# Three-row interleave of the stacked heads, and another order of first loads and products in a four-layer graph kernel

### Which function is being tuned?

```python
def _L0_gnn_ref(x, adjacency, W_q, b_q, W_k, b_k, W_v, b_v, w_g, b_g):
    Q = (x @ W_q + b_q).reshape(B, N, H, hd)      # B 8, N 1024, H 8, hd 32
    K = (x @ W_k + b_k).reshape(B, N, H, hd)
    V = (x @ W_v + b_v).reshape(B, N, H, hd)
    scores = jnp.einsum('bihd,bjhd->bhij', Q, K) / jnp.sqrt(jnp.float32(hd))
    a = x @ w_g[:D]
    c = x @ w_g[D:]
    soul_bias = a[:, :, None] + c[:, None, :] + b_g
    scores = scores + (soul_bias + jnp.log(adjacency + EPS))[:, None, :, :]
    attn = jax.nn.softmax(scores, axis=-1)
    out = jnp.einsum('bhij,bjhd->bihd', attn, V).reshape(B, N, D)
    return out + x
# second layer: single-head graph attention, masked, LeakyReLU, softmax
# third layer: layernorm, 8-head attention with adjacency bias and gate, output product, gelu feed-forward
# fourth layer: 8-head attention with log(adjacency), output product, residual, layernorm
x = _L0_gnn_ref(...)
x = _L1_gnn_ref(...)
x = _L2_gnn_ref(...)
x = _L3_gnn_ref(...)
return x
```

### Which lines change?

The stacking DMAs write rows r, r + 3, r + 6, ... of the 96 in place of a block of 32; both q_cat and k_cat are laid out so. The vector rows are loaded ahead of the stacks. The soul rows of q are issued on SP, ahead of the second adjacency load, and only those of k stay on POOL. Two of the four V pieces are made before the first scores, the other two at steps 0 and 1, the late q pieces at steps 7 and 11 in place of 4 and 5, and the piece called kw at step 15 in place of 10. The fp16 copy of x lies in w_up, so POOL waits for the second late q piece before it writes the first chunk of w_up, and the turning DMAs of unit 4 no longer wait for it.

```diff
--- before.py
+++ after.py
@@ -120,7 +120,8 @@
            {6: 0, 14: 1, 22: 2, 30: 3, 38: 4, 46: 5}]
 
 
-FIRST_PIECES = {0: ("V", 0), 1: ("V", 1), 2: ("V", 2), 3: ("V", 3), 4: ("Q", 0), 5: ("Q", 1), 10: ("kw", 0)}
+FIRST_V = 2
+FIRST_PIECES = {0: ("V", 2), 1: ("V", 3), 7: ("Q", 0), 11: ("Q", 1), 15: ("kw", 0)}
 
 
 def turned_owner(a, u):
@@ -133,9 +134,8 @@
     ring = Ring(3)
 
     def attention(a):
-        if a:
-            for i in range(V_PIECES):
-                ring.add((a, "V", i), "dve")
+        for i in range(V_PIECES if a else FIRST_V):
+            ring.add((a, "V", i), "dve")
         for s in range(LAST_STEP + 1):
             u = s - LAG
             if 0 <= u < UNITS and not by_dma(a, u):
@@ -305,7 +305,7 @@
 
     flat = pt[:, :, :, :, :].rearrange("p a b c d -> p (a b c d)")
     xT = flat[:, 0:DC * N].bitcast(F16).rearrange("p (s c n) -> p s c n", s=2, c=DC)
-    xT_first = flat[:, 4096:4096 + DC * N].bitcast(F16).rearrange("p (s c n) -> p s c n", s=2, c=DC)
+    xT_first = w_up
     late_q = w_down[:, 0].rearrange("p f n -> p (f n)").rearrange("p (s g n) -> p s g n", s=2, g=2)
     soul = flat[:, 0:N].bitcast(F16).rearrange("p (s n) -> p s n", s=2)
     normed = flat[:, 2048:4096].rearrange("p (t d) -> p t d", t=NT)
@@ -351,7 +351,7 @@
     cols_in, rows_in, x_in, fc_in, w_o_in = (sem("cols_in"), sem("rows_in"), sem("x_in"), sem("fc_in"), sem("w_o_in"))
     x_cols_in, w_first_in = [sem(f"x_cols_in{i}") for i in range(DC + 1)], [sem(f"w_first_in{i}") for i in range(3)]
     first_hi, first_lo, v_lo_w = sem("first_hi"), sem("first_lo"), sem("v_lo_w")
-    p_ones, soul_in, a_q_hi = sem("p_ones"), sem("soul_in"), sem("a_q_hi")
+    p_ones, soul_in, soul_q_in, a_q_hi = sem("p_ones"), sem("soul_in"), sem("soul_q_in"), sem("a_q_hi")
     id_zero, id_ready, consts = sem("id_zero"), sem("id_ready"), sem("consts")
     late_in = [sem(f"late_in{i}") for i in range(LATE_SLOTS)]
     late_own, late_split = sem("late_own"), sem("late_split")
@@ -421,10 +421,9 @@
             sp.wait_ge(pe_pv, pvs_before[a] + group - 1)
         elif u == 0 and a == 0:
             sp.wait_ge(soul_in, SOUL_DMAS)
+            sp.wait_ge(soul_q_in, SOUL_DMAS)
         elif u == 0:
             sp.wait_ge(pe_turn, turn.filled((a, "V", V_PIECES - 1)))
-        elif (a, u) == (0, 4):
-            sp.wait_ge(pe_turn, turn.filled((0, "Q", 1)))
         elif u == 8:
             for g, dmas in enumerate(CAT_DMAS):
                 if a or g < 2:
@@ -459,7 +458,7 @@
     PART_ROWS = ((0, 0, 1), (0, 1, 0))
     ROWS = len(PART_ROWS[0]) * HD
     CAT_DMAS = (9, 6, 6)
-    SOUL_ROWS, SOUL_DMAS = 4, 4 * 16
+    SOUL_ROWS, SOUL_DMAS = 4, 2 * 16
     SBQ_DONE, WG_DONE, KW_DONE = 5, 9, 9 + DC
 
     def sp_stack(sp, layer, w, g, halves):
@@ -467,7 +466,7 @@
         sp.wait_ge(v_lo, max(dense.lo_done[layer, "qk", QK[layer].index((g, w, h))] for h in halves))
         n = slice(halves[0] * HALF, (halves[-1] + 1) * HALF)
         for r, part in enumerate(PART_ROWS[w]):
-            sp.dma_start((q_cat, k_cat)[w][32 * r:32 * r + 32, HG * g:HG * g + HG, n], parts[:, w, part, g, n]
+            sp.dma_start((q_cat, k_cat)[w][r:ROWS:3, HG * g:HG * g + HG, n], parts[:, w, part, g, n]
                          ).then_inc(cat_in[2 if (w, halves) == (0, (1,)) else g], 16)
 
     def sp_stack_first(sp, layer):
@@ -486,7 +485,7 @@
 
         sp.wait_ge(turn_free["dve"], turn.nth[turn.index[0, "Q", g]])
         for r, part in enumerate(PART_ROWS[0]):
-            sp.dma_start(q_cat[32 * r:32 * r + 32, HG * g:HG * g + HG, HALF:N], late_q[:, part, g, :]
+            sp.dma_start(q_cat[r:ROWS:3, HG * g:HG * g + HG, HALF:N], late_q[:, part, g, :]
                          ).then_inc(cat_in[2], 16)
 
     def pool_soul_rows(pool):
@@ -494,8 +493,14 @@
         pool.wait_ge(v_lo, dense.lo_done["soul", 1])
         for part in range(2):
             pool.dma_start(k_cat[ROWS + part:ROWS + part + 1, :, :], soul[0:H, part, :]).then_inc(soul_in, 16)
-            pool.dma_start(q_cat[ROWS + 2 + part:ROWS + 3 + part, :, :], soul[P // 2:P // 2 + H, part, :]
-                           ).then_inc(soul_in, 16)
+
+    def sp_soul_rows(sp):
+
+        sp.wait_ge(p_ones, 2)
+        sp.wait_ge(v_lo, dense.lo_done["soul", 1])
+        for part in range(2):
+            sp.dma_start(q_cat[ROWS + 2 + part:ROWS + 3 + part, :, :], soul[P // 2:P // 2 + H, part, :]
+                         ).then_inc(soul_q_in, 16)
 
     def pe_bank(pe, ring, key):
 
@@ -668,10 +673,11 @@
             sp.dma_start(x_cols[:, 1], t["x_cols"][:, 1]).then_inc(x_cols_in[DC], 16)
             sp.dma_start(w_first[:, 2], t["w_first"][:, 2]).then_inc(w_first_in[2], 16)
             sp_load_adj(sp, 0)
+            sp.dma_start(first_rows, t["rows"][0:FIRST_ROWS].partition_broadcast(P)).then_inc(rows_in, 16)
             sp_stack(sp, 0, 0, 0, (0,))
             sp_stack(sp, 0, 1, 0, (0,))
             sp_stack(sp, 0, 1, 0, (1,))
-            sp.dma_start(first_rows, t["rows"][0:FIRST_ROWS].partition_broadcast(P)).then_inc(rows_in, 16)
+            sp_soul_rows(sp)
             sp_load_adj(sp, 1)
             sp_stack(sp, 0, 0, 1, (0,))
             sp_stack(sp, 0, 1, 1, (0, 1))
@@ -689,7 +695,7 @@
                 sp_turn_unit(sp, 0, u)
                 if u == 0:
                     sp_load_adj(sp, 3)
-                if u == 4:
+                if u == 8:
                     for g in range(2):
                         sp_stack_late_q(sp, g)
                     sp.dma_start(x_sb[:, :, :], t["x_rows"]).then_inc(x_in, 16)
@@ -755,6 +761,8 @@
                     src = staged[:, i % LATE_SLOTS, :]
                     hi, lo = (late_part(name, k, part) for part in range(2))
 
+                    if (name, k) == ("up", 0):
+                        pool.wait_ge(pe_turn, turn.filled((0, "Q", 1)))
                     if (name, k) == ("down", 0):
                         pool.wait_ge(cat_in[2], 16 * CAT_DMAS[2])
                     if i == LATE_ENDS["qkv1"]:
@@ -938,6 +946,7 @@
                 if u == 0:
                     if a == 0:
                         pe.wait_ge(soul_in, SOUL_DMAS)
+                        pe.wait_ge(soul_q_in, SOUL_DMAS)
 
                     pe.wait_ge(v_lo, dense.lo_done[STACK[a], "qk", 7 if a else FIRST_QK - 1])
                 rows = ROWS if a else ROWS + SOUL_ROWS
@@ -1002,8 +1011,6 @@
                     if a == 0 and s in FIRST_PIECES:
                         kind, i = FIRST_PIECES[s]
                         if kind == "V":
-                            if i == 0:
-                                pe.wait_ge(v_lo_w, 1)
                             pe_v(pe, 0, i)
                         elif kind == "Q":
                             late_q_product(i)
@@ -1123,6 +1130,9 @@
             layer0_qk((2,))
             soul_product(1)
             layer0_qk((3, 4, 5))
+            pe.wait_ge(v_lo_w, 1)
+            for i in range(FIRST_V):
+                pe_v(pe, 0, i)
 
 
             attention(0, {HALF_FREE - 1: lambda: layer1_turn_x(0), OUT_TURNED: lambda: k_product(0)})
@@ -1335,7 +1345,7 @@
                 act.activation(late_q[:, 0, g, :], bank_tr[:, turn.bank((0, "Q", g)), :], ACT.Identity,
                                bias=col("sbq0", g)).then_inc(a_q_hi, 1)
 
-            attention(0, {4: lambda: take_late_q(0), 5: lambda: take_late_q(1),
+            attention(0, {7: lambda: take_late_q(0), 11: lambda: take_late_q(1),
                           HALF_FREE: lambda: act_take_xT(act, dense, 1, 0), OUT_TURNED: lambda: take_k(0)})
 
             act_take_xT(act, dense, 1, 1)
@@ -1488,8 +1498,8 @@
                                   row.to_broadcast([P, 2, D]), ALU.add).then_inc(turn_free["dve"], 1)
 
             def attention(a, meanwhile):
-                if a:
-                    take_v(a, 0)
+                for i in range(1 if a else FIRST_V):
+                    take_v(a, i)
                 for s in range(LAST_STEP + 1):
                     if s < UNITS:
                         biased(a, s)
@@ -1659,7 +1669,7 @@
             split_soul(1)
             dve_split_qk(dve, dense, 0, (3, 4, 5))
 
-            attention(0, {6: spread_kw, 12: k_offset,
+            attention(0, {6: spread_kw, 9: k_offset,
                           HALF_FREE: lambda: dve_split_xT(dve, dense, 1, 0)})
 
             dve_split_xT(dve, dense, 1, 1)
```

### Where does the old version spend its time?

The page is one execution under the profiler, slowest core; times in us unless marked ns, Lnnn a source line. Parts: engine busy times, 40 slices in busy tenths (PEclk is TensorE's granted clock), DMA queues, the critical chain, the costliest instruction groups (busy, mean ns, idle before and its releaser), DMA issues.

```text
span 569.6 us, 11654 instructions; the slowest of 8 cores (565.3 to 569.6 us)
## 1 busy us (share of the span) xinstructions
PE 517.7 (91%) x4378; PEld 350.0 (61%) x4378; DVE 466.2 (82%) x886; ACT 425.8 (75%) x734; POOL 303.6 (53%) x215
## 2 busy tenths in 40 slices
PE   7588899999997898989999999889998799999994
PEld 4255566666667785565667676645865566666662
DVE  4369999999768987798989999585348899899977
ACT  4458999998726446599999998585337899999970
POOL 5234458677863504987585814657023457483431
PEclk9879999999999899999999999999999799999999
DMA  6898997867524242955041333500039784644431
GB/s 169 160 181 125 200 168 113 188 131 159 94 76 138 94 129 43 126 97 121 23 79 71 72 80 54 137 14 2 2 56 144 115 149 84 141 75 60 79 68 75
DMA packets 102806, 58.24 MB, mean 102 GB/s; under 512 B 86720, under 2 KB 93632, under 8 KB 102624
## 3 DMA queue, kind: packets, MB, share of 16 engines
q1 hardware_dynamic: 102624, 57.45, 52.6%
q0 software_dynamic: 128, 0.07, 0.1%
HBM read 25.97 MB, written 1.05 MB: 47 GB/s over the span
## 4 chain that ended last, share of the span: by engine, by line
PE 61%; DVE 15%; ACT 10%; issue 6%; DMA 5%; SPq 1%; POOL 1%; DVEq 0%; POOLq 0%; ACTq 0%
PE bank_tr L957 18%; PE bank_sc L524 10%; PE bank_sc L948 10%; PE bank_o L1035 9%; DVE probs L1419 6%; PE bank_o L964 5%; ACT probs L1278 4%; PE bank_sc L1161 4%; DMA q_cat<-pt 3%; DVE pt L626 2%; PE bank_tr L1074 2%; ACT pt L1242 2%; PE bank_tr L524 2%; DVE pt L1476 1%; DVE pt L635 1%
## 5 line engine op out<-in xcount | busy, mean ns | idle before, releaser
L1419 DVE CUSTOM_DVE_ANT_0 probs<-bank_sc,ring_adj 128x1024 f32<-128x1024 f32 x168 | 203.1, 1216 | 12.5 <-PE bank_sc L948 12.2
L1278 ACT ACTIVATE probs<-probs,low_units 128x1024 f32<-128x1024 f32 x168 | 192.4, 1146 | 22.1 <-DVE low_units L1419 16.4
L957 PE MATMUL bank_tr<-ident,probs 128*128 128x128 f32 x1248 | 170.3, 278 | 13.9 <-ACT pt L1242 5.7
L957 PEld LDWEIGHTS bank_tr<-ident,probs 128*128 128x128 f32 x1248 | 141.5, 142 | 59.2 <-issue 19.5
L948 PE MATMUL bank_sc<-k_cat,q_cat 96*128 96x512 f16 (+1 forms) x384 | 113.9, 386 | 18.9 <-DMA q_cat<-pt 11.5
L1476 DVE COPY pt<-bank_tr 128x512 f32<-128x512 f32 x152 | 104.5, 687 | 22.5 <-PE bank_tr L957 20.2
L1242 ACT ACTIVATE pt<-bank_tr 128x512 f32<-128x512 f32 x168 | 97.4, 586 | 17.6 <-PE bank_tr L957 17.1
L1035 PE MATMUL bank_o<-pt,v_sb 128*32 128x256 f32 x1216 | 100.4, 384 | 0.0
L964 PE MATMUL bank_o<-pt,v_parts 128*32 128x256 f16 x480 | 64.9, 274 | 1.7 <-ACT pt L1242 1.7
L964 PEld LDWEIGHTS bank_o<-pt,v_parts 128*32 128x32 f16 x480 | 40.7, 96 | 32.2 <-issue 28.2
L948 PEld LDWEIGHTS bank_sc<-k_cat,q_cat 96*128 96x128 f16 (+1 forms) x384 | 34.7, 99 | 38.6 <-issue 19.2
(11 more groups left out here) (134 smaller groups left out, 815.1 us busy)
## 6 DMA issues: line engine op xcount, KB each, us to landing
ring_adj<-in_adj SPq DMA_DIRECT2D x32, 512.0 KB, 5.8
q_cat<-pt SPq DMA_DIRECT2D x30, 128.0 KB, 6.3
staged<-in_w_late SPq DMA_DIRECT2D x15, 256.0 KB, 3.9
k_cat<-pt SPq DMA_DIRECT2D x18, 128.0 KB, 3.6
k_cat<-pt SPq DMA_DIRECT2D x9, 256.0 KB, 8.6
x_sb<-in_x_rows SPq DMA_DIRECT2D x1, 1024.0 KB, 7.1
rows<-in_rows SPq DMA_DIRECT2D x1, 896.0 KB, 7.9
pt<-in_w_first SPq DMA_DIRECT2D x3, 256.0 KB, 5.9
```

The costliest lines, as they stand in the source:

```text
L957: last = pe.transpose(bank_tr[:, turn.bank((*key, i)), q * P:(q + 1) * P], src[:, (4 * i + q) * P:(4 * i + q + 1) * P], ident[:, :])
L1278: act.activation(probs_slot(a, s), probs_slot(a, s), ACT.Exp, scale=-1.0, bias=lift_slot(s) if by_dma(a, s) else low_slot(s), accum_out=su ...
L1419: dve.tensor_tensor_reduce(probs_slot(a, u), bank_sc[:, 2 * (u % 2):2 * (u % 2) + 2, :], ring_adj[:, tile % 4, :], -1.0, BIG, ALU.add, ALU ...
```

### What were the times without the change?

| what | value |
|---|---|
| median of three runs | 583.66 us (572.24 to 612.48) |
| the profiled execution | 571.81 us |
| span of its slowest core (7) | 569.6 us; the cores span 565.3 to 569.6 us |
| PE busy | 517.7 us (91%) |
| DVE busy | 466.2 us (82%) |
| ACT busy | 425.8 us (75%) |
| POOL busy | 303.6 us (53%) |
| DMA queue of SP | 102624 packets, 57.45 MB, 52.6% of 16 engines |
| q_cat transfers from pt | 30 of 128 KB, 6.3 us from issue to landing |

### What happened to the run time?

New time over old: 0.9846, so faster.

The kernel became faster: the ratio to the kernel before is 0.9846, with a 95% interval of 0.9804 to 0.9889. It took 562.0 to 563.7 us, against 571.1 to 572.2 before. In some executions, the profiled one after the change among them, one half of the chip ran at a lower clock (0.86 against 0.99); they are left out of the times, and lines after the change are read from core 3, in the other half. The span of core 3 is 559.5 us, against 569.4 us before.

What follows compares the result with a forecast made beforehand. The prediction took the entry into layer 1's attention as the bound, where PE waits 8.8 us for a stacking DMA. Its terms, 3 + 2 + 1 + 1 = 7 us off a profiled 571.8, gave 565 us, range 558 to 573.

Steps and rivals of the forecast that it cites:

- The start: Layer 1's attention entry: ACT's first exponential, at 33.34, comes near 31.3 as ACT waits for adjacency tile 1; 2 us won.
- The V pieces in the hole: Layer 1's attention entry: V pieces 0 and 1 move into PE's wait before its first score; 3 us won.
- The late q pieces: First layer's attention: q pieces set apart at steps 7 and 11 lose perhaps 1 us of waits; 1 us won.
- The row spread: Later layers' stacking transfers: third-row writes shorten PE's waits of 2.7 plus 2.4 us by a fifth; 1 us won.
- The way to the other side: Second adjacency load lands 4 us later, strided rows no faster, ACT starts late, late q pieces disturb full steps: about 575 us.

### Why was the prediction right in its sum and wrong in most of its terms?

The forecast was 565 us, 7 us less than the profiled 571.8, with a range of 558 to 573; the kernel took 562.0 to 563.7, a ratio of 0.9846 to the kernel before. The main cause has two parts of like size. The first layer's first exponential starts 4.7 us sooner, mostly because the order of the first loads changed; and the stacking transfers, written to every third row, no longer hold up the third and fourth layers, 4.3 us. Everything else nearly cancels: from the first exponential to the 25th the kernel takes 47.7 us, against 47.8 before.

**The start: right in what holds it, more than twice too small.** The forecast gave 2 us, on the ground that ACT must take the logarithm of the second adjacency tile first, and that this tile would land where it did. ACT does wait for it, but the tile does not land where it did: it is issued later (21.3 against 19.8 us), and its logarithm still starts at 26.4 in place of 28.8. From issue to landing it took 8.9 us before, 8.5 with the row spread alone, 6.4 with the order alone (blocks put back, all else changed) and 5.1 with both. The row spread alone left the first exponential at 32.3 us, where it was (32.1), as the first score still waited for the soul rows of q; with the order alone it started at 28.5, against 27.4 after the change. So the order is worth 3.6 of the 4.7 us. The end of the projections differs by up to 4 us from core to core, whatever the edit; counted from it, the first exponential came after 11.1 us before, 10.6 with the spread alone, 7.4 with the order alone and 6.0 with both, which says the same. With the two q soul transfers given back to POOL, and thereby behind the adjacency tile, the first score moved from 24.6 to 27.1 us, the first exponential to 29.4, and the ratio to 0.9890: these 2 x 16 KB carry about 2 us of the start, and 4 us of the whole, as the first six units took 1.8 us more as well. In that kernel the logarithm of the second tile still started at 25.5 us, 6.0 us after its issue, so the soul rows are not the main thing that sped up the tile. The vector rows, 384 KB that stood right before the tile and now go ahead of the stacks, are the likely cause; they were not moved by themselves.

**The V pieces in the hole: sized more than twice too large.** The forecast gave 3 us for making two of the four V pieces in PE's wait before the first score. Measured from the first exponential to the 25th, taking the two pieces out of that hole again cost 1.2 us (48.9 against 47.7). The forecast took its sizes, 2.70 and 1.47 us, from rows in which PE was at half clock for the first of them; after the change both together take 2.78 us. Part of the old cost was thus the clock, for which the forecast has no term: with the late q pieces and the reduction at their old steps, and the rest of the change in, these 24 units took 44.9 us against 47.8, so 1.7 us beyond V's 1.2 are won in the first steps, where the granted clock had been at half. No edit isolates this part, but cores of one kernel differ in it. With all V pieces at the steps the clock fell for a few us on three cores, and their first six units took 10.5 to 10.8 us against 9.2 to 9.7 on the other five. With the q soul rows given back to POOL it fell on six cores, 9.8 to 11.0 us against 9.5 on the other two. Before the change it fell on all eight, for 7 to 10 us, and these units took 13.3 to 14.9, there with the late q pieces among them. Rows of core 3, before (window: its length, busy time of PE, PEld, DVE, ACT and POOL, granted clock, DMA share, GB/s):

```profile
21.00:26.00 5.00, 0.00 (x0) 0.00 (x0) 0.80 (x2) 0.56 (x1) 0.09 (x1) 0.99 1.06 205
26.00:31.00 5.00, 1.17 (x3) 0.44 (x4) 0.12 (x1) 1.15 (x1) 0.00 (x0) 0.50 1.10 143
31.00:36.00 5.00, 5.00 (x22) 3.07 (x21) 3.95 (x7) 2.38 (x4) 2.24 (x2) 0.50 1.10 136
```

and with all V pieces at the steps but the new order of loads:

```profile
21.00:26.00 5.00, 3.90 (x30) 2.94 (x31) 3.44 (x8) 1.40 (x2) 0.00 (x0) 1.00 1.01 250
26.00:31.00 5.00, 4.98 (x40) 3.72 (x38) 4.96 (x10) 5.00 (x10) 3.19 (x2) 1.00 1.10 262
```

A PE that stood still from 21 to 29.8 us got 0.50 of full speed, the 1.2 GHz level, from 26 us to 36 us; with the short wait this core kept 2.4 GHz.

**The late q pieces: wrong sign.** The forecast gave a gain of 1 us for pieces that stand apart, at steps 7 and 11. With them back at 4 and 5, and the small reduction at step 12 with them, the same 24 units took 44.9 us, so the new places cost 2.9 us (the median core took 556.6 us against 559.0, the slowest 562.7 against 562.9). The cost of a piece was the right thing to look at, but spacing the pieces did not lower it. Putting only the reduction back, which the change moves from step 12 to 9 and the forecast does not mention, won 1.6 of that. At step 9 it meets a two-input instruction of POOL, and takes 1.80 to 2.26 us on four cores in place of 0.42. The Trainium skill, in "SBUF — State Buffer", section "Who interferes with whom", says that a DVE instruction with two SBUF inputs contends with a GpSimd instruction that reads SBUF; this trace agrees, with 1.80 us beside POOL's 2.13 and 0.41 us apart from it. Where it was slow the clock fell too, on 26 cores of 26, against 4 of the 22 others with the q pieces at the same steps, so the 1.6 us hold both. The other 1.3 us come with the q pieces, and with the kw piece, which was put back along with them; the traces show a longer round trip. The piece holds one of three banks until ACT and DVE have taken it, and both take it in program order, behind the unit of their step. PE finished the first piece at 38.80 us, ACT took it at 40.80, behind an exponential that itself waited 1.58 us for DVE; PE then stood 2.12 us. At step 4 ACT took it 0.8 us after PE was done (33.27, 34.10). DVE was late for unit 7 at least in part through 1.19 us of copies that stand in its step 6; that they are the reason was read from the trace and not tried.

**The row spread: right place, four times too small.** The forecast let a fifth off the waits of the later layers, 1 us. The transfers went from 6.3 to 2.8 us for q_cat and from 3.6 to 2.3 and 8.6 to 4.3 for k_cat (medians of the profiled executions, before and after), the waits of 2.6 and 2.4 us vanished, and the edit alone brought 0.9 + 0.8 + 2.4 us in those layers and a ratio of 0.9919. What the forecast had not seen is that all 16 DMA engines read as busy while they moved little. Core 3 before, the fourth layer's stacks, 434 to 446 us:

```profile
DMA  9999999999999998999999999999999999999999
GB/s 109 123 150 116 109 157 123 116 130 137 109 109 171 130 99 109 137 109 116 147 143 150 147 143 143 147 154 143 143 150 140 154 147 133 120 147 142 49 223 278
```

The engines are busy in nine tenths or more of the time at a mean of 138 GB/s. In the kernel after the change with only the blocks put back, the stacks of this layer move at 137 GB/s, and with every third row at 238 (424 to 437 us and 424 to 433 us). The rows written are all that differs between these two. The single packet shows it too: one of 1,024 bytes took 127 ns in blocks and 69 ns in every third row, on average. With the first two parts in every second row of 64, and the third in a block, the rate and the waits (2.0 and 2.0 us) were nearly those of blocks, and such a packet took 118 ns. The Trainium skill, in "SBUF — State Buffer", section "Door 1: The DMA port swizzle", says that rows 0 to 63 reach the same 8 of 16 ports as rows 0 to 31, while rows from 64 on reach the other 8. By that rule blocks and every second row should be alike, and every third row of 96 better, and the runs agree, with 567.0 us for every second row, 566.5 for blocks and 562.9 for every third. By its figure of about 218 GB/s for 8 ports the blocks would, as an estimate, still move more than the 138 measured here, so the number of ports is not shown to be the whole of it.

**The way to the other side** was a kernel slowed to 575 us by a tile that lands 4 us later, by strided rows that land no faster, and by late q pieces that disturb full steps. The tile landed sooner and the strided rows faster; the late q pieces did disturb the full steps.

The sum came near, 7 us forecast against 9, because two terms were too small by 2.7 and 3.3 us and two too large by 1.8 and 3.9, with 1.7 us of clock not counted at all. The right range owes something to that: it was luck that errors of four terms nearly cancelled.

### What carries over to other kernels?

When a DMA view shows every engine busy and few GB/s, look at which rows one transfer reaches: a stack that permutes the contraction rows alike on both sides is free to spread them. Small transfers that the next product waits for go ahead of the large ones, whatever queue issues them. And a piece that is moved out of a hole or into a later step takes its round trip through in-order engines with it, so look at what stands in front of it on each, two-input work of DVE beside POOL's included.

### What was unexpected of the hardware?

A DVE reduction of 256 columns took 1.80 to 2.26 us beside POOL's 2.13 us subtraction, and 0.42 us alone: 1.4 us or more for a 0.4 us instruction. Two transfers of 16 KB took 5.9 us beside a tile of 512 KB, and the like two from the same queue 2.7 us with the tile issued behind them. With the late q pieces at steps 7 and 11 and the reduction at step 9 the granted clock fell in the middle of the attention; after the change, core 3:

```profile
36.00:41.00 5.00, 3.84 (x21) 1.76 (x18) 4.91 (x10) 3.42 (x8) 2.13 (x1) 1.00 0.78 172
41.00:46.00 5.00, 3.60 (x16) 3.10 (x17) 4.12 (x6) 3.83 (x7) 2.69 (x2) 0.66 0.25 70
```

With the pieces at steps 4 and 5 and the reduction at 12 it stayed:

```profile
41.00:46.00 5.00, 4.20 (x31) 3.23 (x30) 4.96 (x11) 5.00 (x10) 2.27 (x2) 1.00 0.15 43
```

On this core PE had just stood 2.12 us for the first piece when the clock fell, and its next eight transposes took 1.93 us in place of 1.04: a wait of two microseconds was paid twice. On five other cores the clock fell later, after the slow reduction.
